# Causal attention of the tail: scores as 32-row tiles two groups at a time, masked queries of four heads from VectorE, exp and mask on 1024 columns

### Which function is being tuned?

```python
qkv = linear(x, Wqkv).reshape(B, S, 3, Hh, Wd_)        # B=4, S=128, Hh=16, Wd_=8
scores = jnp.einsum('bhcqd,bhckd->bhcqk', qc, kk) / np.sqrt(Wd_)
mask = (kidx <= W + j) & (kidx >= j + 1) & ((kidx >= W) | (cidx > 0))
scores = jnp.where(mask[None, None], scores, jnp.finfo(scores.dtype).min)
attn = jax.nn.softmax(scores, axis=-1)
out = jnp.einsum('bhcqk,bhckd->bhcqd', attn, vv)
```

### What was edited?

A causal step is now a pair of groups of one sequence, four steps a half. Each group's scores are a matmul over its own 32 rows (its four heads) into its own bank; so that the queries need to be zeroed only by the head's rank in its group, one tile of four heads serves all four groups, and VectorE alone makes it, ahead of the safety test and in memory of the cross-attention's outputs. Exp and mask work on both banks at once (1024 columns), the scores of a step wait for the exp of the step before, the values follow one step behind, and the wait for the last key copies moves to the split of the tokens ahead of the experts. The places of the tail's pieces in the loop and after it are changed to suit. The branch with a maximum (taken when scores may be large) is changed alike and left out below.

```diff
-ST = HB * G
+ST = HB * G // 2
...
-        starts = [region("khi"), region("kx", 1)]
-        qblk = place_half("qblk", [P, HB, H, T], starts)
-        starts = [region("qx"), starts[1]]
+        starts = [region("po_sb"), region("po_sb", 1)]
+        qblk = place_half("qblk", [P, HB, GH, T], starts)
+        starts = [region("qx"), region("kx", 1)]
...
-            NT * 3 + m for m in (0, *range(2, 10), 10, 11, 13, 14, 16, 20, 22, 23, 24, 25, 26, 28)]
-        TAIL_ACT = [TAIL_PE[n] // 2 * 2 + 1 for n in (1, 4, 7, *range(9, 17), 20, 23, 24, 25, 26)]
...
-        PLACES_PE = [0, 1.4, 2.4, 8, 9.6, 13.7, 17.2, 18.4, 21.5, *(24 + 1.2 * st for st in range(ST)), 34.5, 35.7, 37.5,
-                     39, 40.2, 43.8, 45, 45.9, 46.8, 47.7, 48.6, 50, 54.5, 56]
-        PLACES_ACT = [1.9, 10.8, 19.7, *(25.2 + 1.2 * st for st in range(ST)), 39.4, 46, 47, 48, 49, 59.2]
-        PLACES_DVE = [0.7, 3.2, 5.3, 8.6, 12, 14.3, 16.4, 17.8, 20.5, 21.9, 33, 37, 38, 40.9, 42.6, 44, 46.6, 47.5, 48.4, 49.3,
-                      50.2, 51.5, 53.2, 55, 56.5, 56.9, 62.3]
-        PLACES_POOL = [5, 16, 20, *(26 + 1.2 * st for st in range(ST)), 42, 53]
-        BESIDE_POOL = 3 + ST + 1
+            NT * 3 + m for m in (0, 2, 4, 6, 8, 10, 12, 14, 16, 19, 21, 22, 23, 24, 26, 28)]
+        TAIL_ACT = [TAIL_PE[n] // 2 * 2 + 1 for n in (1, 4, 7, *range(9, 9 + ST), 10 + ST + 1, *range(13 + ST + 1, 17 + ST + 1))]
+
+
+
+        PLACES_PE = [0, 1.4, 2.4, 8, 9.6, 13.7, 17.2, 18.4, 21.5, *(23 + 2.2 * st for st in range(ST)), 33.2, 35,
+                     36.5, 37.7, 41.3, 42.5, 43.4, 44.3, 45.2, 46.1, 47.5, 52, 53.5]
+        PLACES_ACT = [1.9, 10.8, 19.7, *(24.2 + 2.2 * st for st in range(ST)), 36.9, 43.5, 44.5, 45.5, 46.5, 56.7]
+        PLACES_DVE = [0.7, 3.2, 5.3, 8.6, 12, 14.3, 16.4, 17.8, 20.5, 21.9, 29.5, 34.5, 35.5, 38.4, 40.1, 41.5, 44.1, 45, 45.9,
+                      46.8, 47.7, 49, 50.7, 52.5, 54, 54.4, 59.8]
+        PLACES_POOL = [5, 16, *(25 + 2.2 * st for st in range(ST)), 39.5, 50.5]
+        BESIDE_POOL = 2 + ST + 1
...
-                pool.wait_ge(qk_saved[a], 2)
-                if a == 0:
-                    for g in range(G):
-                        pool.wait_ge(k_rep[g], K_REP * B)
-                for g in range(G):
-                    causal_q_group(pool, a, 1, g).then_inc(qblk_pool[a], 1)
-                    pool.wait_ge(qblk_pool[a], g + 1)
-                yield
                 for st in range(ST):
 
-                    b, g = st // G, st % G
+                    b, pair = st // 2, st % 2
                     pool.wait_ge(e2_exp[a], st + 1)
-                    e2_of = e2[a][b][:, GH * g:GH * g + GH, :]
+                    e2_of = e2[a][b][:, 2 * GH * pair:2 * GH * pair + 2 * GH, :]
                     pool.affine_select(out=e2_of, in_=e2_of, compare_op=ALU.is_ge, fill=0.0, base=0,
-                                       pattern=[[0, GH], [1, T]], channel_multiplier=-1).then_inc(e2_ready[a], 1)
+                                       pattern=[[0, 2 * GH], [1, T]], channel_multiplier=-1).then_inc(e2_ready[a], 1)
...
                     act.wait_ge(s2_ready[a], st + 1)
-                    nc.scalar.activation(e2[a][b][:, GH * g:GH * g + GH, :].rearrange("p i q -> p (i q)"),
-                                         bank((BY, BZ)[st % 2]), ACT.Exp).then_inc(e2_exp[a], 1)
+                    nc.scalar.activation(e2[a][b][:, 2 * GH * pair:2 * GH * pair + 2 * GH, :].rearrange("p i q -> p (i q)"),
+                                         ps[:, BY:BY + 2, :].rearrange("p n q -> p (n q)"), ACT.Exp).then_inc(e2_exp[a], 1)
...
+            link(dve.tensor_reduce(ranksel[:, :], headsel[:, :].rearrange("p (g i) -> p i g", g=G), AX.X, ALU.add))
...
-                if a == 0:
-                    for g in range(G):
-                        dve.wait_ge(k_rep[g], K_REP * B)
+                for b in range(HB):
+                    dve.tensor_tensor(qblk[a][:, b, :, :], qT2[a][:, bass.ts(b, T)].unsqueeze(1).broadcast_to([P, GH, T]),
+                                      ranksel[:, :].unsqueeze(2).broadcast_to([P, GH, T]),
+                                      ALU.mult).then_inc(qblk_ready[a], 1)
                 dve.wait_ge(bound2_sums[a], 1)
                 link(dve.tensor_reduce(maxsum2[0:1, :], ps[0:1, BZ, 0:H], AX.X, ALU.max))
                 dve.tensor_scalar(fast2[0:1, a:a + 1], maxsum2[0:1, :], SAFE_SCORE, None,
                                   ALU.is_le).then_inc(fast2_ready[a], 1)
                 dve.wait_ge(fast2_ready[a], 1)
-                for g in range(G):
-                    causal_q_group(dve, a, 0, g).then_inc(qblk_dve[a], 1)
                 dve.nop(nofuse=True)
...
-                causal_shifts(range(G + 2))
+                causal_shifts(range(3))
                 save_attention(0)
-                causal_shifts(range(G + 2, ST))
+                causal_shifts(range(3, ST))
...
                 dve.wait_ge(normed_saved[a], 4)
+                if a == 0:
+                    for g in range(G):
+                        dve.wait_ge(k_rep[g], K_REP * B)
...
                 def causal_scores(st):
 
-                    b, g, out = st // G, st % G, (BY, BZ)[st % 2]
+                    b, pair = st // 2, st % 2
                     if st == 0:
                         pe.wait_ge(v2_ready[a], 1)
-                    if st >= 2:
-                        pe.wait_ge(e2_exp[a], st - 1)
-                    pe.wait_ge((qblk_dve, qblk_pool)[b][a], g + 1)
-                    keys = kT2[a][:, bass.ts(b, T)]
-                    queries = qblk[a][:, b, GH * g:GH * g + GH, :].rearrange("p i q -> p (i q)")
-                    masks = bank(out).rearrange("p (i k) -> p i k", i=GH)
+                    else:
+                        pe.wait_ge(e2_exp[a], st)
+                    pe.wait_ge(qblk_ready[a], b + 1)
+                    groups = [(n, slice(GD * (2 * pair + n), GD * (2 * pair + n) + GD)) for n in range(2)]
+
+                    def masks(n):
+                        return bank(BY + n).rearrange("p (i k) -> p i k", i=GH)
+
+                    def causal(n, rows, start):
+                        return mm(bank(BY + n), kT2[a][rows, bass.ts(b, T)],
+                                  qblk[a][rows, b, :, :].rearrange("p i q -> p (i q)"), start=start, stop=True,
+                                  skip_group_check=True)
+
                     if st == 0 or a == 0:
                         pe.nop(nofuse=True)
                         safe2[0] = pe.value_load(fast2[0:1, a:a + 1], min_val=0, max_val=1)
                     with pe.If(safe2[0] < 1):
...
                     with pe.Else():
-                        mm(bank(out), keys, queries, start=True, stop=True).then_inc(s2_ready[a], 1)
+                        for n, rows in groups:
+                            last = causal(n, rows, True)
+                        last.then_inc(s2_ready[a], 1)
 
                 def causal_values(st):
-                    b, g = st // G, st % G
+                    b, pair = st // 2, st % 2
                     pe.wait_ge(e2_ready[a], st + 1)
                     if st == 0:
                         pe.wait_ge(po_saved, (HB + 1, B)[a] + 2)
-                    if st == G:
+                    if st == 2:
                         pe.wait_ge(po2_saved[a], 1)
-                    for i in range(GH):
-                        h = GH * g + i
-                        last = mm(ps[32 * i:32 * i + VW, BX, bass.ts(g, T)], v2[a][:, b, h, :], e2[a][b][:, h, :],
-                                  start=True, stop=True, skip_group_check=True)
-                    if g == G - 1:
+                    for g in (2 * pair, 2 * pair + 1):
+                        for i in range(GH):
+                            h = GH * g + i
+                            last = mm(ps[32 * i:32 * i + VW, BX, bass.ts(g, T)], v2[a][:, b, h, :], e2[a][b][:, h, :],
+                                      start=True, stop=True, skip_group_check=True)
+                    if pair == 1:
                         last.then_inc(po2_out[a], 1)
 
                 pe.wait_ge(consts_ready, 4)
                 pe.wait_ge(fast2_ready[a], 1)
                 for st in range(ST):
                     causal_scores(st)
-                    if st >= 2:
-                        causal_values(st - 2)
+                    if st >= 1:
+                        causal_values(st - 1)
                     yield
-                for st in (ST - 2, ST - 1):
-                    causal_values(st)
-                    yield
+                causal_values(ST - 1)
+                yield
                 pe.wait_ge(po2_saved[a], HB)
                 yield from attention_out(1, po2[a], w_of("wo"))
                 normed_transposed(2)
```

More of the change, by code:

```diff
@@ L110, in build @@
         headsel = place("headsel", [P, H])
+        ranksel = place("ranksel", [P, GH])
         vec = place("vec", [P, 8 + G])
@@ L144, in build @@
         fast2 = place("fast2", [P, 2], I32)
-        rmax2 = place("rmax2", [P, 2, GH])
```

(47 more changed lines are left out.)

### Where does the old version spend its time?

One profiled execution on the slowest core, in us unless ns is written; L12 is line 12 of the kernel. 1 busy time (PEld: TensorE's weight loads), 2 busy tenths in 40 slices (PEclk: granted clock), 3 DMA queues, 4 the chain that ended last, 5 costly groups with the idle time before them and its releaser, 6 DMA issues.

```text
span 314.6 us, 8452 instructions
## 1 busy us (share of the span) xinstructions
PE 276.0 (88%) x3603; PEld 205.5 (65%) x3603; DVE 138.6 (44%) x352; ACT 170.7 (54%) x242; POOL 39.5 (13%) x60
## 2 busy tenths in 40 slices
PE   7968999959999979999862499999889899989995
PEld 2646875647865758866651144777688726988994
DVE  5672437204347007375510880234477732665121
ACT  1334667973678945767771075886445243324440
POOL 3500001000000000000000773000010552000000
PEclk9975999997999969999996599999999999999999
DMA  6389891888601988101999940000000000000000
GB/s 165 51 180 163 113 244 46 102 148 121 141 2 15 129 131 119 19 3 19 128 140 123 358 179 2 2 2 2 3 2 1 0 5 2 1 2 17 2 0 17
DMA packets 5682, 22.79 MB, mean 72 GB/s; under 512 B 2355, under 2 KB 2964, under 8 KB 3540
## 3 DMA queue, kind: packets, MB, share of 16 engines
q1 hardware_dynamic: 5542, 21.96, 37.8%
q10 hardware_dynamic: 96, 0.20, 0.3%
HBM read 9.17 MB, written 0.26 MB: 30 GB/s over the span
## 4 chain that ended last, share of the span: by engine, by line
PE 71%; SPq 7%; DVE 6%; issue 6%; ACT 5%; DMA 3%; POOL 0%; DVEq 0%; ACTq 0%
PE ps L1078 15%; PE ps L1064 12%; PE ps L1319 9%; SPq L325 7%; PE ps L1230 6%; PE ps L992 5%; ACT probs L503 5%; PE ps L999 4%; PE ps L1007 3%; PE ps L1266 2%; PE ps L1297 2%; DMA ctxT<-in_ctx 2%; PE ps L1299 2%; PE ps L1298 2%; PE ps L1241 2%
## 5 line engine op out<-in xcount | busy, mean ns | idle before, releaser
L503 ACT ACTIVATE probs<-ps 128x1024 f32<-128x1024 f32 x128 | 123.6, 1023 | 53.2 <-PE ps L1064 52.3
L1078 PE MATMUL ps<-probs,vx 128*9 128x128 f32 x2048 | 71.6, 280 | 3.0 <-issue 2.7
L1064 PE MATMUL ps<-qx,kx 49*128 49x256 f32 x512 | 53.6, 321 | 10.7 <-issue 5.5
L1078 PEld LDWEIGHTS ps<-probs,vx 128*9 128x9 f32 x2048 | 50.5, 92 | 14.1 <-issue 4.1
L1064 PEld LDWEIGHTS ps<-qx,kx 49*128 49x128 f32 x512 | 37.4, 195 | 32.7 <-issue 17.3
L558 ACT ACTIVATE hid<-ps 128x256 f32<-128x256 f32 x64 | 22.7, 383 | 20.6 <-PE ps L1299 20.6
L1319 PE MATMUL ps<-w,hid 128*128 128x128 f32 x256 | 32.2, 276 | 1.8 <-DVE y L944 1.7
L1319 PEld LDWEIGHTS ps<-w,hid 128*128 128x128 f32 x256 | 30.2, 192 | 2.5 <-issue 2.5
L444 POOL TENSOR_TENSOR rstd<-rstd,neg_half 128x2 f32<-128x2 f32 (+1 forms) x8 | 6.2, 776 | 162.7 <-DVE rstd L789 89.9
L1297 PE MATMUL ps<-tThi,w1hi 128*128 128x256 f32 x64 | 19.7, 308 | 1.0 <-ACT hid L558 0.4
L944 DVE SCALAR_TENSOR_TENSOR y<-ps,gates,y 128x128 f32<-128x128 f32 x32 | 9.7, 345 | 22.3 <-PE ps L1319 22.3
(11 more groups left out here) (207 smaller groups left out, 315.5 us busy)
## 6 DMA issues: line engine op xcount, KB each, us to landing
kx<-khi SPq DMA_DIRECT2D x60, 128.0 KB, 4.7
w<-in_w SPq DMA_DIRECT2D x2, 2048.0 KB, 12.2
kx<-klo SPq DMA_DIRECT2D x30, 128.0 KB, 4.4
ctxT<-in_ctx SPq DMA_DIRECT2D x4, 768.0 KB, 7.4
wa<-in_wa SPq DMA_DIRECT2D x1, 960.0 KB, 8.0
kx<-khi SPq DMA_DIRECT2D x6, 64.0 KB, 2.5
xb<-in_x SPq DMA_DIRECT2D x1, 256.0 KB, 2.7
wout<-in_wout SPq DMA_DIRECT2D x1, 256.0 KB, 7.8
```

The source lines that it names most:

```text
L503: nc.scalar.activation(probs[:, m % NBUF_P, :].rearrange("p (a n) -> p a n", a=2), score_buf(m), ACT.Exp).then_inc(probs_ready, 1)
L1064: last = mm(ps[:, 2 * (m % 2) + p, bass.ts(n, 2 * T)], kx[rows, par, g, k:k + P], qx[rows, b, g, :, :].rearrange("p i q -> p (i q)"), star ...
L1078: last = mm(ps[32 * i:32 * i + VW, PO + par, bass.ts(g, T)], vx[:, par, 2 * t + n, GH * g + i, :], probs[:, m % NBUF_P, bass.ts(4 * (i // ...
```

### How fast was the old version?

| | |
|---|---|
| timed, median of 3 | 321.86 us |
| the profiled execution's own time, its span | 316.3 us, 314.6 us |
| TensorE matmul busy, mean granted clock | 276.0 us (88%), 0.945 |
| ScalarE, VectorE, GpSimd busy | 170.7, 138.6, 39.5 us |
| causal scores, L1230 (half a and half b together) | 9.2 us of idle ahead of them |
| idle of GpSimd ahead of its masked queries in half a | 19.4 us, until the key copies landed |

### What was predicted before the run?

It took the wait for key copies to bound the tail's first half and TensorE, running back to back, the second; 321.9 - 6.5 (first half) + 0.3 = 315.7 us, range 311.5 to 320.5.

### Did it help?

The edit cost 3.2% of the run time.

The changed kernel took 328.62 us (median of 4, 326.38 to 329.16), the kernel before 322.88 us beside it (319.58 to 323.93): slower, with a ratio of 1.032 (95% interval 1.025 to 1.039). The ratio leaves disturbed executions out, so it isn't the quotient of the two medians.

What follows compares the result with a forecast made beforehand.

Steps and rivals of the forecast that it cites:

- the removed wait: First half of the tail: queries built elsewhere end VectorE's 12.16 us wait for key copies; some 6.5 us stay gained.
- The wait for the split: First half: third-step values need VectorE's first save, behind the expert weights' split; split allowed 1 us earlier, save at 187.7.
- 11.3 us against 11.9: Second half: pair steps and a last mask of about 1.25 us give no gain, perhaps 0.5 us lost.
- the price of a pair of scores: Second half: two 32-row tiles side by side take about 1.1 us; with exp 1.03 and signalling 0.2, 2.3 to 2.4 a step.
- The way named as strongest to slower: Tiles run serially, second-half step 3.4 us (+4); first-half split wait takes 8 us, drops clock; about 325 us; slower 0.04.

### Why was the prediction wrong?

**The main cause.** The kernel became slower, 328.62 against 322.88 us, because TensorE's granted clock was at its lower level, 1.2 instead of 2.4 GHz, in most of both causal stages. Scores that use 32 rows of the array bring it down, or keep it down, even while TensorE works without a break: with one group of heads a step and 32 rows TensorE was busy for 19.80 of half b's 20.50 us at a mean clock of 0.58 and the kernel took 330.24 us; the same kernel with 128 rows took 315.09 us. The one edit that makes the scores of the kernel before use 32 rows raised it from 322.49 to 336.73 us, and the time from the issue of the expert weights to the end from 143.8 to 159.7 us. And in the changed kernel, 23 matmuls over 128 rows, whose results nobody reads, put where TensorE idled in half b, brought the clock back to 1.00 there and the time to 322.77 us, 0.999 of the kernel before beside it.

**Half a: the removed wait, forecast as a gain of 6.5 us.** The wait for the key copies did go (12.16 us on VectorE, 7.96 us on TensorE), and counted from the issue of the expert weights TensorE began the causal scores 8.7 us sooner. But the stretch from that issue to the start of half b shrank from 55.7 to 54.3 us only. The forecast had the last causal values end about 20.5 us after the issue, where before they ended after 27.0: they ended after 24.3, and about half of that gain was lost again behind them. With the scores over 128 rows and all else as changed, the values ended after 21.5 us and the stretch was 51.1 us, a gain of 4.6. The lower clock is one difference between the two: in the changed kernel it lay at 0.50 from about 171 to 184 us and again from 191 to 201, and the main loop's own matmuls slow down with it (1.89 us for 32 passes of the values instead of 1.06). The first fall isn't the work of the 32 rows: the clock was low already when the first of these scores began, behind 1.90 us of idle. That it stayed low is: in the kernel with one group a step and 128 rows it was low at the first scores too (3.83 us for two groups) and back within 7 us (1.13 us for a group at 180.2 us), and with 32 rows and one group a step it stayed at 0.50 for 29 us (171 to 200) in which TensorE was busy without a break. How much of the 3.2 us between 54.3 and 51.1 is the clock is not separated: in the changed kernel the weights also landed later after their issue, 11.1 against 9.3 us, so VectorE's split ended 18.6 instead of 16.8 us after it (17.2 before, and 16.2 in the forecast). The remaining 1.9 us of the miss stand even with 128 rows: there the values ended 1.0 us later than forecast, and 0.9 us were lost behind them, where the forecast lost nothing. The wait for the split was foreseen. With the save moved ahead of the split TensorE's two idles for it went, but a new one of 2.67 us for a mask came up, the stretch shrank by only 1.1 us more, and the kernel took 329.45 us.

**Half b: forecast as 11.3 us against 11.9, or some 0.5 us lost; measured 15.7 against 12.8.** The step of the prediction that failed here is the price of a pair of scores, put at 1.1 us, with 2.3 to 2.4 us for a step: it took for granted that TensorE keeps its full clock in half b. The mechanism was right, the two 32-row tiles do run side by side: the first pair took 1.13 us. The others took 2.08, a step about 3.5 us, at clock 0.50. The prediction counted what the pair step makes TensorE wait (exp and signalling, some 1.2 us) as that time alone, and took every other duration from rows at full clock. With the gaps filled by matmuls over 128 rows a pair took 1.13 us throughout and a step 2.6 us.

**Behind half b's causal attention: not priced at all, measured 6.2 us lost (50.6 to 56.8).** Here the lower clock lasted until 273 us, head transposes took 1.97 instead of 1.09 us and expert matmuls about twice their time, and the lower clock returned from 294 to 297 us, behind 1.92 us of waiting for VectorE's accumulation. With the clock held by the added matmuls, 3.0 us remained. About 1.4 us of that are 12 expert matmul passes (0.12 us each) that the kernel before did inside its causal stage and that the new places put behind it; the rest is waiting, of which 1.92 us stand ahead of one expert matmul where it was 0.87.

**The way named as strongest to slower was half right.** It had the two tiles running one after the other (they don't) and a step of 3.4 us in half b (it was about 3.5), for about 325 us, at a chance of 0.04 for slower. Its number came about through the clock, which was named for half a alone.

**What the parts of the change are worth.** The early queries alone (VectorE builds them in a small tile of four heads and no longer waits for the key copies), with one group a step and 128 rows, give 315.09 us, 0.980 of the time of the kernel before (interval 0.965 to 0.995). On top of them the 32 rows alone give 330.24 us and the pair steps alone, with a pair's two matmuls one after the other, 324.43 us, and both together, which is the change, 328.62 us. The costs do not add; why is not shown, but in each of the two TensorE's clock falls somewhere in or behind half b's causal stage. Taking back only the pair steps would have saved nothing, taking back only the 32 rows 4 us. The gain of 2% can't be had in that form, though: the small query tile is zeroed only by the head's rank, so scores over all 128 rows add up four heads. No run has the early queries, 128 rows and the right scores together; that needs the large query tile, four times as many elements for VectorE to write.

The Trainium skill, page "TensorE: Matmul & The Clock Gate", Part 1, describes the gate as setting the clock by how busy TensorE has recently been. The trace agrees for the fall behind the waits at the end of half b in the changed kernel with 128 rows (1.72 and 0.82 us of waiting, then 1.97 us for the transposes) and differs in the one-group kernel with 32 rows, where TensorE was busy for 97% of the stage (19.80 of 20.50 us) at a clock of 0.58; here the measurement decides. The same page's table "Why this matters for your kernels" has a single matmul over 32 rows take as long as one over 128, which holds here while the clock is up: 1.12 us a group in both.

### What carries over to other kernels?

A matmul over fewer rows took TensorE no less time here (1.12 us either way), and it cost the clock for itself and for everything that ran around it, so price a change to narrow tiles by what dense work remains in the stretch, at both clocks. Where a stage must be thin, check the granted clock there by windows before looking for waits: here a move that ended two waits of some 2 us and opened one of 2.67 was worth 1.1 us, and adding 23 useless matmuls was worth 6.1 (151.0 to 144.9 us from the issue of the weights to the end). When one change makes several moves, run them apart: the early queries came out at 0.980 of the time before, and the two other moves hid it.

### What did the runs show of the hardware that was not expected?

- The row count of a matmul counts for the clock, not the zeros in its data. The kernel before contracts 128 rows of which 96 hold zeros in the queries, and holds 1.00 in half b's causal stage; the same products over the 32 rows alone run at 0.64 in the mean of that stage.
- Scores over 32 rows keep the clock from rising, too: in half a of the same two kernels it was back at 1.00 by 181 us with 128 rows, and stayed at 0.50 from 181 to 200 us with 32 rows, with TensorE busy in all 19.00 us.
- Two 32-row matmuls in different rows and banks overlap almost wholly: four passes of 512 columns take 1.13 us for a pair, against 1.98 us over 128 rows.
- Dense matmuls of no use kept the clock up across thin ones: 23 of them, 5.8 us of TensorE's time in half b's causal stage, held it at 1.00 and brought the kernel from 328.62 us (1.032 of the kernel before) to 322.77 us (0.999).
- A mask of 1024 columns on GpSimd took 1.09 us by itself and 3.69 us beside VectorE's split of the weights.
- What in the 32-row matmul lowers the clock isn't shown: only rows were varied, not the width of the weights or the type.
